# Four graph layers on eight cores: the second graph's row tiles looked at one tile sooner, and its transposed tiles asked for behind its first norms

## The chip, the cores and the metric

The kernel runs on all 8 cores of one Trainium2 chip. Each core works on two of the 16 graphs, and no core waits for another. A time is device microseconds of one execution, that of the slowest core; of several runs the median stands.

A core has five engines, each with its own queue of instructions that it works off in order: TensorE (PE in the rows; PEld is its loading of weights), VectorE (DVE), ScalarE (ACT), GpSimd (POOL) and SyncE (SP). An instruction waits at the head of its queue for semaphores that other engines or transfers (DMA) raise, and everything behind it in that queue waits too. Transfers are issued from SP's and POOL's queues.

## What is computed

Each graph has 1024 nodes with 256 features and a matrix `adj` of zeros and ones. Four layers follow each other, each of the form `x = layernorm(x + layer(x, adj))`:

```python
# layers 0 and 2
norm = (sum(|adj|, -1) + 1e-6) ** -0.5          # layer 2: sum(adj, -1)
f_hom = adj @ ((x @ theta) * norm) * norm
gate = sigmoid(x @ W_t + b_t)
out = elu(gate * f_hom + (1 - gate) * (x @ W_h))
# layer 1
h = x @ W.T;  A = adj / (sum(adj, -1) + 1e-9)
out = leaky_relu(c0 * h + c1 * A @ h + c2 * A @ A @ h + c3 * A @ A @ A @ h + b)
# layer 3
out = adj @ (x @ weight) + bias
```

## The kernel before

A step is one layer of one graph: step 0 is layer 0 of the first graph, step 1 is layer 0 of the second, and so on, eight steps in all (`ORDER`). A graph's 1024 rows are 8 tiles of 128 rows; two tiles make a pair. TensorE's float32 work is split into a high part and a remainder (`f_hi` and `f_lo`, `xt_hi` and `xt_lo`): ScalarE copies the high part out of PSUM, VectorE subtracts it to get the remainder.

`adj` is loaded twice for each graph. The transposed tiles (`adj`, from `in_adj_t`) feed the products. POOL issues them: for the first graph tile by tile, for the second in two halves of four tiles (2 MB each, `SECOND_LOADS`, `load_second`, L1251; the entry for n = 0 is empty). The row tiles (`stage_adj`, from `in_adj_rows`, 0.5 MB each) are there to be looked at only, and SP issues them into a ring of five places (L405): a place is free again when both looks at its last tile are over (`stage_free`, L396).

A row tile is looked at twice. ScalarE sums it (`degrees`, L744, the rows with line L751), which gives the degree of each node. VectorE tests it (`mask`, L961, lines L969 and L975): it collects any bits that a zero or a one does not have, to know whether the products may be done in the fast form. POOL makes norms from the degrees of a pair (`find_norms`, L1264). The table `LOOKS` (L71) says in which step, in which of its two parts (before the product or in it, False or True) and at which tile a row tile is looked at; ScalarE and VectorE read the same table.

A step of layer 0 has two parts. Before the product, for each tile t (`through_weights`, L479): TensorE multiplies the transposed x by two weights at once (line L504) and then by the gate's weight (the logits, L518). ScalarE copies `side` and `f_hi`, the latter with the norm of its tile; VectorE adds the gate's bias (`logits`, L1060, line L1065) and makes `f_lo` (L1072). There are three banks for the x products and two for the logits, so that TensorE's tile t waits for VectorE's `f_lo` of t - 3, and its logits for VectorE's logits of t - 2. The second tile's logits (t = 1) wait until VectorE has read the last tile of the product before, and the product's third block waits for the last logits.

In the product (`product`, L544) TensorE multiplies the transposed tiles by `f_hi` and `f_lo`, each a block of two matmuls. In step 1 three output tiles are begun together (`BEGUN_TOGETHER`): the blocks go over the eight row blocks m, and for each over the three output tiles; then the other five follow one by one. A row block needs its transposed tile and `f_lo` of its tile. Behind the product's tiles 3 to 6 TensorE transposes x of the next step, one pair at a time (`turn`, L445), into two banks: pair u waits until VectorE has made `xt_lo` of pair u - 2. VectorE mixes each tile of the product with the gate (`read_last`, L1098, line L1107; each second tile is followed by L1111), makes `xt_lo` of the pair that was turned (`turned`, L1005, line L1008), and adds x back and takes the statistics for the layer norm (`residual`, L1128, lines L1136 to L1159). POOL makes the deviations (`inverse_deviation`, L1290), with which ScalarE normalises (L822).

The rows of step 0's product and step 1's first part are the place of the change. There VectorE's order, in the loop at L1196 to L1216, is: test a row tile, mix a tile, make `xt_lo`, add x back; ScalarE's, at L897 to L922: sum a row tile, normalise, copy `xt_hi`, exponentials.

Of the kernel before, what the change touches and what calls it, by code (L numbers as in the profile page):

```python
# [69 lines left out]

LOOKS = ({(0, False, 0): [0, 1], (0, False, 1): [2, 3], (0, False, 2): [4], (0, False, 3): [5], (0, False, 4): [6],  # L71
          (0, False, 5): [7]},
         {(0, True, 5): [0], (0, True, 6): [1], (0, True, 7): [2], (1, False, 0): [3], (1, False, 1): [4],
          (1, False, 2): [5], (1, False, 3): [6], (1, False, 4): [7]})

BEGUN_TOGETHER = (3, 3, 2, 2, 2, 2, 2, 2)

# [58 lines left out]
def gnn_stack(nc, x, adj_rows, adj_t, weights, small, out):  # L136
# [9 lines left out]
    with ExitStack() as ctx:  # L146
# [6 lines left out]
        def sem(name):  # L153
            return ctx.enter_context(nc.semaphore(name))
# [62 lines left out]
        load_second = sem("load_second")  # L217
# [109 lines left out]
        def x_bank(step, t):  # L327
            return x_banks(step)[t % len(x_banks(step))]
# [27 lines left out]
        def looked_at(step, in_products, t):  # L356
            return [(STEPS[s], m) for s in range(SLOTS) for m in LOOKS[s].get((step.place, in_products, t), [])]
# [5 lines left out]
        def stage_of(s, m):  # L363
            n = PASSED.index((s, m))
            return n % STAGES, n // STAGES + 1
# [593 lines left out]
        def _(dve):  # L959

            def mask(step, m):  # L961
                r, count = stage_of(step.slot, m)

                dve.wait_ge(staged[r], 16 * count)
                tile = stage_adj[:, r, :].bitcast(I32)
                if m:

                    dve.wait_ge(dve_masked.sem, dve_masked.at(step, m))
                    nc.vector.scalar_tensor_tensor(odd_bits, tile, SIGN_OR_LOW_BITS, odd_bits, ALU.bitwise_and,  # L969
                                                   ALU.bitwise_or).then_inc(dve_masked.sem, 1)  # L970
                    return
                if step.slot:

                    dve.wait_ge(act_sums.sem, act_sums.at(step.before(), 1))
                nc.vector.tensor_scalar(odd_bits, tile, SIGN_OR_LOW_BITS, None,  # L975
                                        ALU.bitwise_and).then_inc(dve_masked.sem, 1)
# [198 lines left out]
            for step in FRONT:  # L1175
                before = step.before()
                for t in range(T):
                    for tile in looked_at(step, False, t):
                        mask(*tile)
                    if step.gated:  # L1180
                        logits(step, t)
                    else:
                        dve.wait_ge(pe_x.sem, pe_x.at(step, t + 1))
                    remainder(step, 0, t, x_bank(step, t)[:, 0:D], norm_of(step, t) if step.gated else 1.0)
                    if step.place == 3 and t == SUMS_AFTER:
                        take_sums(step)
                    if step.place == 0 and t == TURNED_FIRST - 1:
                        for u in range(TURNED_FIRST, PAIRS):
                            turned(step, u)
                    if before is not None and t in residual_places(step):  # L1190
                        residual(before, 2 + residual_places(step).index(t))
                if step.layer == 0:
                    find_flag(step)
                if step.place == 1:
                    take_sums(STEPS[2])
                for stage in range(step.last_stage + 1):  # L1196
                    if step.place == LATE_SPLIT and stage == 1:
                        split_weights(range(EARLY, MATRICES))
                    for t in range(T):
                        if step.layer == CHAIN and stage == 0 and t == 2:  # L1200
                            residual(before, 3)
                        if stage < step.last_stage:
                            chain_link(step, stage, t)
                            continue
                        for tile in looked_at(step, True, t):
                            mask(*tile)
                        if step.place == 1 and t in (0, 2):
                            residual(before, 2 + t // 2)
                        read_last(step, t)
                        if 3 <= t < 3 + PAIRS:  # L1210
                            if step.after().layer == LAST:
                                part(FINAL[0], t - 3)
                            else:
                                turned(step.after(), t - 3)
                        if t in (3, 5):
                            residual(step, t // 2 - 1)  # L1216
# [29 lines left out]
        def _(pool):  # L1246
# [92 lines left out]
            for step in FRONT:  # L1339
# [39 lines left out]
                    load_second(0)  # L1379
                if step.place == 1:  # L1380
                    inverse_deviation(before, 3)
                if step.place == 0:
                    load_second(1)
                inverse_deviation(step, 0)
                if step.place == 0:
                    find_norms(STEPS[1], 0)
                inverse_deviation(step, 1)
                if step.layer == CHAIN:
                    find_plain_norms(step)
# [59 lines left out]
```

## Time and profile before

| | us |
|---|---|
| median of 3 runs | 317.74 |
| lowest and highest run | 316.93, 328.55 |
| the profiled execution | 316.99 |
| its span on the slowest core | 315.2 |
| its span on the other cores | 312.6 to 315.1 |

| engine | busy us in the span | share |
|---|---|---|
| TensorE, matmuls | 292.4 | 93% |
| VectorE | 216.0 | 69% |
| ScalarE | 168.1 | 53% |
| GpSimd | 122.9 | 39% |

The busy shares are means over the whole span, and matmuls overlap each other, so that 93% is not TensorE at its peak. The transfers run in the first quarter: the page shows 266 to 363 GB/s from 8 to 71 us and next to nothing from then to the stores at the end. TensorE's granted clock is at its upper level throughout.

A row of a timeline reads: start in us from the beginning of the span, duration in us, engine, line, operation, what it writes and reads, count; in square brackets the idle time of the engine just before it, where there was some, and what ended it.

### The profile page before, as it was taken

How to read it: one execution, taken by the hardware profiler on the slowest of the kernel's cores; microseconds unless marked ns; L12 is line 12 of the kernel's file. 1: busy time of each engine (PE TensorE's matmuls, PEld its weight loads, DVE VectorE, ACT ScalarE, POOL GpSimd, SP SyncE). 2: the span in 40 equal slices, each digit the busy share in tenths (PEclk: the TensorE clock that was granted, in tenths of full speed). 3: DMA queues.
4: the chain of work that ended last, by engine and by line, in shares of the span. 5: the costliest groups of instructions: out<-in, count | busy, mean ns of one | idle time of the engine just before them, and what ended most of it. 6: DMA issues, size and time to landing. Idle time of an engine off the chain costs nothing.

```text
span 315.2 us, 5781 instructions; the slowest of 8 cores (312.6 to 315.2 us)
## 1 busy us (share of the span) xinstructions
PE 292.4 (93%) x2120; PEld 274.7 (87%) x2120; DVE 216.0 (69%) x475; ACT 168.1 (53%) x360; POOL 122.9 (39%) x213
## 2 busy tenths in 40 slices
PE   2599998899989899999999999999999999999990
PEld 1488897779989899999999999989998999788990
DVE  0698389778997774368764437684797659984483
ACT  2699648996756242124531202498368864644341
POOL 0163624327648400015840001434143322877653
PEclk9999999999999999999999999999999999999997
DMA  7999999991000000000000000000000000000042
GB/s 141 363 332 336 285 266 338 316 305 42 2 1 2 0 2 0 2 0 3 0 2 0 2 0 2 0 2 2 2 1 0 2 0 2 1 0 2 0 168 104
DMA packets 6846, 23.87 MB, mean 76 GB/s; under 512 B 672, under 2 KB 1056, under 8 KB 6560
## 3 DMA queue, kind: packets, MB, share of 16 engines
q1 hardware_dynamic: 4608, 15.08, 15.5%
q0 software_dynamic: 2208, 8.39, 8.4%
q8 instruction: 19, 0.31, 0.4%
q14 instruction: 11, 0.09, 0.1%
HBM read 21.37 MB, written 2.10 MB: 74 GB/s over the span
## 4 chain that ended last, share of the span: by engine, by line
PE 59%; DMA 15%; DVE 12%; ACT 4%; issue 4%; POOL 3%; SPq 2%; DVEq 0%; POOLq 0%; ACTq 0%
PE product_ps L571 33%; DMA stage_adj<-in_adj_rows 11%; PE product_ps L621 9%; PE x_ps L504 6%; DMA adj<-in_adj_t 4%; PE product_ps L504 2%; PE logit_ps L518 2%; PE product_ps L518 2%; PE turn_ps L461 2%; DVE y L1140 2%; DVE mixed L1107 2%; PE x_ps L657 1%; DVE y L1136 1%; ACT f_hi L751 1%; DVE f_lo L1072 1%
## 5 line engine op out<-in xcount | busy, mean ns | idle before, releaser
L571 PE MATMUL product_ps<-f_hi,adj 128*128 128x256 f32 x640 | 158.0, 287 | 2.1 <-DVE side L1086 1.1
L571 PE MATMUL product_ps<-f_lo,adj 128*128 128x256 f32 x640 | 155.1, 283 | 0.0
L571 PEld LDWEIGHTS product_ps<-f_hi,adj 128*128 128x128 f32 x640 | 122.6, 192 | 4.1 <-DVE side L1086 1.5
L571 PEld LDWEIGHTS product_ps<-f_lo,adj 128*128 128x128 f32 x640 | 122.7, 192 | 0.0
L1294 POOL TENSOR_SCALAR rstd<-mean_var 128x2 f32<-128x2 f32 x31 | 8.0, 259 | 125.5 <-DVE mean_var L1159 124.8
L822 ACT ACTIVATE x<-y,shift,rstd 128x256 f32<-128x256 f32 x62 | 33.8, 593 | 38.6 <-POOL shift L1300 38.6
L713 ACT ACTIVATE xt_hi<-turn_ps 128x512 fp32r<-128x512 f32 x24 | 14.0, 593 | 43.2 <-PE turn_ps L461 43.2
L1072 DVE SCALAR_TENSOR_TENSOR f_lo<-product_ps,norms,f_hi 128x256 fp32r<-128x256 f32 x40 | 19.2, 480 | 25.5 <-ACT f_hi L910 25.1
L910 ACT ACTIVATE f_hi<-product_ps,norms 128x256 fp32r<-128x256 f32 x32 | 14.5, 472 | 34.9 <-PE product_ps L571 34.9
L1086 DVE SCALAR_TENSOR_TENSOR side<-product_ps,norms,side 128x256 f32<-128x256 f32 x48 | 22.6, 474 | 9.7 <-PE product_ps L571 9.7
L504 PE MATMUL x_ps<-w_hi,xt_hi 128*128 128x512 f32 (+1 forms) x64 | 24.3, 379 | 4.1 <-DVE w_lo L1165 3.3
L621 PE MATMUL product_ps<-adj,f_hi 128*128 128x512 f32 (+1 forms) x80 | 26.6, 348 | 0.2 <-DVE f_lo L1014 0.2
L621 PE MATMUL product_ps<-adj,f_lo 128*128 128x512 f32 (+1 forms) x80 | 26.4, 347 | 0.0
L1298 POOL TENSOR_TENSOR rstd<-rstd,minus_half 128x2 f32<-128x2 f32 x31 | 23.4, 754 | 2.6
L504 PE MATMUL x_ps<-w_lo,xt_hi 128*128 128x512 f32 (+1 forms) x64 | 23.9, 374 | 0.0
L504 PE MATMUL x_ps<-w_hi,xt_lo 128*128 128x512 f32 (+1 forms) x64 | 23.8, 371 | 0.0
L1008 DVE TENSOR_TENSOR xt_lo<-turn_ps,xt_hi 128x512 fp32r<-128x512 f32 x24 | 16.3, 684 | 8.6 <-ACT xt_hi L713 8.6
L1107 DVE SCALAR_TENSOR_TENSOR mixed<-product_ps,norms,gate 128x256 f32<-128x256 f32 x32 | 14.8, 475 | 10.3 <-PE product_ps L571 10.3
L461 PE MATMUL turn_ps<-identity,x 128*128 128x128 f32 x96 | 15.0, 285 | 6.2 <-DMA x<-in_x 6.1
L1287 POOL TENSOR_TENSOR side<-side,stage_adj 128x512 f32<-128x512 f32 x12 | 16.0, 1336 | 10.1 <-ACT gate L804 10.1
L751 ACT ACTIVATE f_hi<-stage_adj 128x1024 fp32r<-128x1024 f32 x16 | 17.1, 1067 | 4.9 <-DMA stage_adj<-in_adj_rows 4.9
L1072 DVE SCALAR_TENSOR_TENSOR f_lo<-x_ps,norms,f_hi 128x256 fp32r<-128x256 f32 x24 | 11.6, 482 | 10.7 <-ACT f_hi L847 10.4
(144 smaller groups left out, 607.1 us busy)
## 6 DMA issues: line engine op xcount, KB each, us to landing
stage_adj<-in_adj_rows SPq DMA_DIRECT2D x16, 512.0 KB, 10.8
adj<-in_adj_t POOLq DMA_DIRECT2D x8, 512.0 KB, 10.7
adj<-in_adj_t POOLq DMA_DIRECT2D x2, 2048.0 KB, 15.6
x<-in_x SPq DMA_DIRECT2D x4, 512.0 KB, 7.2
stage_adj<-in_weights SPq DMA_DIRECT2D x1, 1024.0 KB, 7.3
out<-x SPq DMA_DIRECT2D x1, 1024.0 KB, 3.9
out<-x SPq DMA_DIRECT2D x3, 256.0 KB, 3.1
gate<-in_weights SPq DMA_DIRECT2D x1, 512.0 KB, 8.1
```

The source lines that it names most:

```text
L461: last = nc.tensor.transpose(turn_ps[u % 2][:, k, t * P:(t + 1) * P], xs[s][:, 2 * u + t, k * P:(k + 1) * P], identity[:, :])
L504: last = nc.tensor.matmul(x_bank(step, t)[:, 0:width * D], x_part[:, k, tile], w_part[:, k, first:first + width, :], start=n == 0, stop=n ...
L571: last = nc.tensor.matmul(product_bank(step, stage, t), block, f, start=(m == 0 and part is f_hi), stop=(m == T - 1 and part is f_lo))
L621: last = nc.tensor.matmul(unit_bank(step, i)[:, at:at + width], f, block, start=(m == 0 and part is f_hi), stop=(m == T - 1 and part is f_lo))
L751: nc.scalar.activation(unread, stage_adj[:, r, :].rearrange("p (t d) -> p t d", d=D), ACT.Abs, accum_out=sums[:, step.slot, 0, m:m + 1]).t ...
L822: last = nc.scalar.activation(xs[step.slot][:, t, :], y_buffer(step, u)[:, t % 2, :], ACT.Identity, scale=rstd[:, t:t + 1], bias=shift[:, ...
L1008: nc.vector.tensor_tensor(xt_lo[:, :, at], turn_ps[u % 2][:, :, :], xt_hi[:, :, at].bitcast(F32), ALU.subtract).then_inc(dve_xt.sem, 1)
L1072: nc.vector.scalar_tensor_tensor(f_lo[:, b, t, :], source, scale, f_hi[:, b, t, :].bitcast(F32), ALU.mult, ALU.subtract).then_inc(dve_f.se ...
L1086: nc.vector.scalar_tensor_tensor(side[:, t, :], source, norms[:, s, CONV + stage + 1, t:t + 1], side[:, t, :], ALU.mult, ALU.add).then_inc ...
L1107: nc.vector.scalar_tensor_tensor(mixed[:, u % 2, t % 2, :], source, norm_of(step, t), gate[:, t, :], ALU.mult, ALU.mult).then_inc(dve_last ...
L1287: nc.gpsimd.tensor_tensor(pair(side, u), pair(side, u), rest(step, u), ALU.mult).then_inc(pool_gate.sem, 1)
L1298: nc.gpsimd.tensor_tensor(at, at, minus_half[:, 0:2], ALU.pow).then_inc(pool_rstd.sem, 1)
```

## The change

Three edits. The table of looks moves every look at the second graph's row tiles one tile of work sooner, on both engines. VectorE, in the product, mixes a tile first and tests a row tile behind it. POOL asks for the first half of the second graph's transposed tiles behind that graph's first norms, where it did so ahead of a deviation of the first graph.

```diff
-         {(0, True, 5): [0], (0, True, 6): [1], (0, True, 7): [2], (1, False, 0): [3], (1, False, 1): [4],
-          (1, False, 2): [5], (1, False, 3): [6], (1, False, 4): [7]})
+         {(0, True, 4): [0], (0, True, 5): [1], (0, True, 6): [2], (0, True, 7): [3], (1, False, 0): [4],
+          (1, False, 1): [5], (1, False, 2): [6], (1, False, 3): [7]})
...
-                        for tile in looked_at(step, True, t):
-                            mask(*tile)
                         if step.place == 1 and t in (0, 2):
                             residual(before, 2 + t // 2)
                         read_last(step, t)
+                        for tile in looked_at(step, True, t):
+                            mask(*tile)
                         if 3 <= t < 3 + PAIRS:
...
-                if step.place == 0:
-                    load_second(1)
                 inverse_deviation(step, 0)
                 if step.place == 0:
                     find_norms(STEPS[1], 0)
+                    load_second(1)
                 inverse_deviation(step, 1)
```

ScalarE's code is not edited: it takes a look at the head of a tile, ahead of the copy of `xt_hi`.

## Rows read from the trace of the kernel before

**Rows 1.** the view of the cores: span and mean granted clock

```profile
core 5: 312.6 us, clock 0.995
core 6: 315.2 us, clock 0.995
```

**Rows 2.** chain of waits, core 6: start us, us, what

```profile
47.04 13.40 DMA stage_adj<-in_adj_rows
...
63.54 1.04 ACT f_hi L751 x2
...
71.64 4.77 PE product_ps L571 x38
```

**Rows 3.** timeline of core 5, TensorE, 53 to 69 us

```profile
53.91 0.38 PE L518 MATMUL product_ps<-w_hi,xt_hi 128*128 128x256 f32 x1 [1.37 <-DVE mixed L1107]
...
56.10 0.39 PE L518 MATMUL logit_ps<-w_hi,xt_hi 128*128 128x256 f32 x1
...
68.13 0.38 PE L571 MATMUL product_ps<-f_hi,adj 128*128 128x256 f32 x1
```

**Rows 4.** timeline of core 6, TensorE, 54 to 72 us

```profile
54.58 0.39 PE L518 MATMUL product_ps<-w_hi,xt_hi 128*128 128x256 f32 x1 [1.36 <-DVE mixed L1107]
...
56.77 0.39 PE L518 MATMUL logit_ps<-w_hi,xt_hi 128*128 128x256 f32 x1
...
62.08 0.39 PE L518 MATMUL logit_ps<-w_hi,xt_hi 128*128 128x256 f32 x1 [0.84 <-DVE gate L1065]
...
65.88 0.47 PE L504 MATMUL x_ps<-w_hi,xt_hi 128*128 128x512 f32 x1 [0.61 <-DVE f_lo L1072]
...
71.02 0.39 PE L571 MATMUL product_ps<-f_hi,adj 128*128 128x256 f32 x1 [0.22 <-DVE gate L1065]
```

**Rows 5.** DMA, core 6, 42 to 46 us; last number: us from issue to landing

```profile
DMA packets 320, 1.17 MB, mean 292 GB/s; under 512 B 35, under 2 KB 35, under 8 KB 319
...
q1 hardware_dynamic: 319, 1.15, 98.7%
...
adj<-in_adj_t POOLq DMA_DIRECT2D x1, 2048.0 KB, 18.4
```

**Rows 6.** timeline of core 6, GpSimd, 41 to 52 us

```profile
41.85 0.86 POOL L1261 DMA_DIRECT2D adj<-in_adj_t  x1 [3.49 <-DMA x<-in_x]
...
49.87 0.23 POOL L1269 TENSOR_SCALAR norms<-sums 128x2 f32<-128x2 f32 x1 [2.89 <-ACT f_hi L751]
50.18 0.71 POOL L1272 TENSOR_TENSOR norms<-norms,minus_half 128x2 f32<-128x2 f32 x1
```

**Rows 7.** DMA, core 6, 54 to 62 us

```profile
DMA packets 765, 2.61 MB, mean 326 GB/s; under 512 B 77, under 2 KB 77, under 8 KB 764
```

**Rows 8.** timeline of core 6, ScalarE, 43 to 47 us

```profile
43.14 0.60 ACT L713 ACTIVATE xt_hi<-turn_ps 128x512 fp32r<-128x512 f32 x1 [0.57 <-PE turn_ps L461]
45.81 1.06 ACT L751 ACTIVATE f_hi<-stage_adj 128x1024 fp32r<-128x1024 f32 x1 [2.08 <-DMA stage_adj<-in_adj_rows]
...
46.87 0.58 ACT L713 ACTIVATE xt_hi<-turn_ps 128x512 fp32r<-128x512 f32 x1
```

**Rows 9.** timeline of core 6, VectorE, 44 to 57 us

```profile
44.98 0.48 DVE L1107 SCALAR_TENSOR_TENSOR mixed<-product_ps,norms,gate 128x256 f32<-128x256 f32 x1
45.38 0.68 DVE L1008 TENSOR_TENSOR xt_lo<-turn_ps,xt_hi 128x512 fp32r<-128x512 f32 x1
45.98 0.68 DVE L975 TENSOR_SCALAR abs_adj<-stage_adj 128x1024 int32<-128x1024 int32 x1
...
56.30 0.42 DVE L1065 TENSOR_TENSOR gate<-logit_ps,constants 128x256 f32<-128x256 f32 x1
```

**Rows 10.** timeline of core 6, VectorE, two tests of the first graph in a row

```profile
16.81 2.54 DVE L969 SCALAR_TENSOR_TENSOR abs_adj<-stage_adj,abs_adj 128x1024 int32<-128x1024 int32 x2
```

**Rows 11.** timeline of core 5, VectorE

```profile
55.63 0.42 DVE L1065 TENSOR_TENSOR gate<-logit_ps,constants 128x256 f32<-128x256 f32 x1
```

**Rows 12.** timeline of core 5, ScalarE

```profile
42.97 1.05 ACT L751 ACTIVATE f_hi<-stage_adj 128x1024 fp32r<-128x1024 f32 x1
```

## The prediction, made before the changed kernel was built or run

> **What bounds the kernel now.** I read the views in this order: the cores, the chain of waits, then the timelines of one stretch. The cores come first, because the time is that of the slowest: spans run from 312.6 us on core 5 to 315.2 on core 6 [rows 1], and the profiled execution took 316.99 us, 1.8 more than its longest span. (The median shown, 317.74, is of three runs; the faster two are 316.93 and 317.74, so repeats differ by 0.8 us.)
>
> The chain of waits on core 6 shows where the change can act. Up to 71 us TensorE does not set the pace. The chain runs through a row tile of the second graph that was asked for at 47.04 us and took 13.40 us to land, and through the looks behind it [rows 2]. Core 5 starts the third block of the second graph's product at 68.13 us [rows 3], core 6 at 71.02 us [rows 4], and their spans differ by 2.6 us [rows 1]. So what is late at 71 us is late at the end, one for one, and nearly all that the cores differ by is made before it. I therefore work out one number: the start of that third block.
>
> TensorE's timeline on core 6 between the two products has four waits: 1.36, 0.84, 0.61 and 0.22 us, all released by VectorE [rows 4]. The 1.36 is the second tile's logits, which need the bank of the last mixed tile; core 5 has that wait too, at 53.91. It does not have the next two: from the third tile's logits at 56.10 to the third block at 68.13 it needs 12.03 us [rows 3], core 6 from 56.77 to 71.02 needs 14.25. So core 6 loses up to 0.84 + 0.61 + 0.22 = 1.67 us to rows that come late; the rest is VectorE's order.
>
> **The change, part by part.** I number the second graph's row tiles r0 to r7.
>
> *The transposed load asked for later.* Now its first half (2 MB) lands 18.4 us after it is issued at 41.85 us [rows 5, 6]. Behind the first norms it goes out when r1 has been looked at on ScalarE, near 48.7 (below), plus about 1 us for the norms (0.31 us from 49.87, then 0.71 [rows 6]): near 49.9, 8 us later. From 42 to 46 us SP's queue moved 319 of the 320 packets, at 292 GB/s [rows 5]: the load's first 4 us moved nothing, so r0, which lands at 45.8, lands then in either kernel. With both queues the traffic is 326 GB/s [rows 7]. Alone, SP's 0.5 MB tiles take 1.8 us each at 292 GB/s, so r2 to r5 land every 1.8 us behind r1 (47.5), r5 near 54.7 where the chain has it at 60.44 [rows 2]. That frees the waits of 0.84 to 0.22 us: at most -1.67 us. r7 is asked for when r2 has been looked at, near 55, with at most r6 ahead of it; 1 MB at half of 326 GB/s is 6.4 us, so it is there at 61.4, and its look stands where r6's stands now, at 63.54 [rows 2]. Hidden.
>
> Queued behind the load on POOL are the deviations of the first graph's second pair. What uses them on ScalarE runs just ahead of that 63.54, ten us later, so the 0.86 us of issuing [rows 6] costs nothing; without that cover it would cost 0.9.
>
> *Looks one tile sooner.* The number of looks is the same on both engines; what counts is what each stands in front of. ScalarE now copies the second turned pair at 43.14, and r0 only comes at 45.81 [rows 8]. In the changed kernel that copy runs behind r0's look, as the third copy does now, at 46.87 [rows 8], and VectorE's remainder of the pair, now at 45.38 [rows 9], starts at 47.5. Ahead of it VectorE has only the fifth mixed tile (44.98) and r0's test (0.60), so it stands idle for 1.5 us. TensorE's last transposes wait for the same pair and come 1 us late; that is hidden, as TensorE then waits longer for VectorE's last mixed tile.
>
> From 47.5 VectorE has no gap up to the first logits. Today that stretch, from the remainder at 45.38 to the logits at 56.30, is 10.92 us and holds the tests of r0 to r3 [rows 9]. Now r0's is done ahead of it and r4's is added: 10.92 - 0.60 (45.98 to 46.58 is that step) + 1.27 (two tests in a row take 2.54 [rows 10]) = 11.6 us. First logits: 47.5 + 11.6 = 59.1.
>
> TensorE's third logits wait until the first are read: now 56.30 + 0.42, and a start at 56.77 [rows 4, 9]; then 59.1 + 0.42 + 0.05 = 59.6. Behind that point the rows are in time and the looks are one fewer, so I take core 5's 12.03 us: 59.6 + 12.0 = 71.6, against 71.02.
>
> *Mixing before testing.* With the looks moved, a test ahead of each mix would put four tests before the last mixed tile; the exchange leaves three there, as now. That keeps the wait of 1.36 us from growing by another 1.2. It is no gain over today.
>
> *Sum on core 6.* From the third logits on, 12.03 us in place of 14.25: -2.2. r4's test in place of r0's ahead of the first logits: +0.7. Chain begun at 47.5 in place of 45.38: +2.1. Together +0.6: 71.6. On a core whose r0 is there in time, as on core 5, only r4's test is added ahead of logits on which TensorE waits at once (logits at 55.63 [rows 11], TensorE at 56.10): +1.3, span 312.6 to 313.9. Core 6 goes to 315.8, and a core like core 5 would have to be at 314.5 now to pass it. The time is 316.99 + 0.6 = 317.6 us.
>
> A rule speaks against the change too. The Trainium skill, "SBUF — State Buffer", section "Who interferes with whom" and the warning under "SBUF: two separate sides", says that a load issued from GpSimd can be held up while VectorE, in some forms of its instructions, keeps the port through which the load's descriptors are written. The trace agrees only so far that the load's first 4 us brought no traffic [rows 5]; whose doing that is, no row shows. By this rule the load's first phase, moved among VectorE's tests, could take longer; that would be a way into rival 3, whose numbers do not come from it.
>
> **Rivals.**
>
> 1. *The rows' relief wins.* For it: 13.40 us for one row tile, and TensorE's later waits. It needs r0 before VectorE is through with the fifth mix (45.4), so that the pair is not held. Then the remainder starts at 45.98 instead of 47.5: third block at 70.1, time 316.1; if ScalarE's saved look covers r4's test too, the full -1.67 gives 315.3. Against it: r0 had no load beside it, and still came at 45.8.
>
> 2. *r0 later still.* ScalarE began r0's look at 42.97 on core 5 [rows 12] and at 45.81 on core 6 [rows 8], so executions can differ by 1 us on the last core. Each us costs a us: 318.6 at one.
>
> 3. *The transposed tiles come late (slower).* Place: the fifth row block of the product, ten blocks behind the third, each two matmuls of 0.126 us (38 take 4.77 [rows 2]): 71.6 + 2.5 = 74.1 us. First half: 49.9 + 18.4 = 68.3, in time for 70.9. Second half, behind it on the same queue: 2 MB at 292 to 326 GB/s is 6.4 to 7.2 us, so 74.7 to 75.5. This bound is crude, as the first half's 18.4 us were shared with row tiles, yet it passes 74.1; from there every us costs one, and at 2 us over the time is 319.6. Against it: 8 us at 292 instead of 326 GB/s put back only 0.3 MB, 1 us of traffic; all is loaded near 70 now, so it would be near 71.
>
> 4. *It does nothing*: 317.0, within the forecast's range.
>
> **Chances.** Forecast, 316.8 to 318.4 us: 0.52. Relief, 315.3 to 316.8: 0.25. r0 later: 0.13. Transposed tiles late: 0.10. The range 315.6 to 319.2 leaves out the end of the relief and most of the last. 2% is 6.3 us, about what a measurement of this kernel can tell from no change. All waits of TensorE in the stretch add up to 3.0 us, so a gain over 2% has 0.02; a loss over 2% needs the transposed tiles over 5 us late: 0.03.
>
> **What the profile would show.** Right: r2 to r5 landing about 1.8 us apart; ScalarE's second copy behind r0's look; VectorE idle ahead of that pair's remainder on the slow cores; two tests in a row, and first logits near 59 on core 6 and near 57 on core 5; no gap on TensorE behind the third logits; spans closer together, the fast cores up by 1.3 us. Wrong: a TensorE wait for a transposed tile (rival 3), gaps behind the third logits (then ScalarE paces), or third blocks before 70.5 on every core (rival 1).

## The result, and the profile after

The changed kernel takes 319.76 us (median of 6 runs, 318.72 to 320.78) where the kernel before, run beside it, takes 317.44 (median of 6): ratio 1.008, 95% interval 1.0056 to 1.0103. One run of the kernel before (328.55 us) fell into a slower state of the chip and is left out of the ratio. By the bound of 2% this is no change, but it is a loss of 1.8 to 3.3 us, and it lies above the range that was given. The profiled execution took 320.6 us, with core 4 as the slowest; in the five other runs of the changed kernel the slowest were cores 6, 0, 2, 5 and 6, so what follows for core 4 is one execution's case of something that can befall any core.

The cores of the changed kernel, span and granted clock, answering to [rows 1]:

```profile
core 3: 313.0 us, clock 0.993
core 4: 318.8 us, clock 0.994
...
core 6: 316.1 us, clock 0.990
```

Core 6, on which the prediction was worked out, is at 316.1 (forecast 315.8). Core 4 is the slowest, 4.9 us over its span before. So the table has every core, each cell before → after, in us: when r0 landed, when the third block of the second graph's product began, when its last transposed tile landed, and the span.

| core | r0 landed | third block | last transposed tile | span |
|---|---|---|---|---|
| 0 | 45.1 → 45.3 | 70.8 → 71.6 | 69.6 → 74.2 | 315.1 → 315.7 |
| 1 | 43.4 → 44.0 | 69.5 → 70.3 | 67.7 → 72.1 | 313.8 → 314.7 |
| 2 | 44.0 → 46.3 | 69.4 → 72.3 | 68.2 → 75.1 | 313.3 → 316.4 |
| 3 | 45.3 → 40.8 | 69.5 → 69.0 | 69.4 → 70.6 | 313.6 → 313.0 |
| 4 | 45.7 → 46.5 | 69.7 → 72.3 | 68.6 → 76.4 | 313.9 → 318.8 |
| 5 | 42.4 → 44.2 | 68.1 → 71.3 | 66.8 → 73.6 | 312.6 → 315.4 |
| 6 | 45.8 → 45.3 | 71.0 → 71.7 | 70.1 → 74.5 | 315.2 → 316.1 |
| 7 | 42.8 → 44.2 | 68.9 → 70.6 | 67.8 → 74.4 | 312.9 → 316.7 |

Two things are to be seen. The third block begins 1.5 us later on the mean (69.6 → 71.1). Part of that is r0, which lands elsewhere in each execution; compared at a like r0 it is 1.3 us (43.4 to 44.3: 69.5 → 70.7) and 1.7 us (45 and later: 70.3 → 72.0). And the last transposed tile lands 1.2 to 7.8 us later on every core. On cores 4 and 7 TensorE waits for it, and those two spans grow by more than their third block does.

TensorE's timeline of core 6 after, answering to [rows 4]:

```profile
55.57 0.39 PE L518 MATMUL product_ps<-w_hi,xt_hi 128*128 128x256 f32 x1 [1.80 <-DVE mixed L1107]
...
59.09 0.58 PE L518 MATMUL logit_ps<-w_hi,xt_hi 128*128 128x256 f32 x1 [0.48 <-DVE gate L1065]
...
71.68 0.39 PE L571 MATMUL product_ps<-f_hi,adj 128*128 128x256 f32 x1
```

The waits of 0.84, 0.61 and 0.22 behind the third logits are gone; from there to the third block it is 12.59 us (14.25 before). The third logits come at 59.09 (56.77 before), and nothing behind them waits. That it is not 12.03, as on core 5 before (and 11.97 to 12.21 on the seven other cores after), is TensorE's clock. The table by stretches of core 6 (from and to, us; busy us and instructions of TensorE, its weight loads, VectorE, ScalarE, GpSimd; granted clock; DMA share, GB/s):

```profile
54.00:56.40 2.40, 0.83 (x7) 0.84 (x8) 2.37 (x5) 2.40 (x6) 2.07 (x4) 1.00 0.99 256
56.40:60.50 4.10, 3.62 (x14) 2.63 (x13) 4.00 (x6) 3.23 (x8) 3.29 (x4) 0.58 1.08 306
60.50:72.00 11.50, 11.46 (x68) 9.93 (x66) 8.01 (x17) 10.49 (x29) 2.20 (x3) 1.00 1.05 310
```

Behind a stretch in which TensorE was busy 0.83 of 2.40 us, with the wait of 1.80, the granted clock fell to 0.58 in the mean over 4.1 us, most of it at the lower of its two levels (1.2 GHz). Before, no core fell there; after, core 6 alone did. Why the first logits, and with them the third, come late is in VectorE and ScalarE of core 6, answering to [rows 8, 9, 10]; first VectorE's timeline, then ScalarE's:

```profile
45.57 0.68 DVE L975 TENSOR_SCALAR abs_adj<-stage_adj 128x1024 int32<-128x1024 int32 x1
46.96 0.69 DVE L1008 TENSOR_TENSOR xt_lo<-turn_ps,xt_hi 128x512 fp32r<-128x512 f32 x1 [0.70 <-ACT xt_hi L713]
...
56.15 2.55 DVE L969 SCALAR_TENSOR_TENSOR abs_adj<-stage_adj,abs_adj 128x1024 int32<-128x1024 int32 x2
58.62 0.42 DVE L1065 TENSOR_TENSOR gate<-logit_ps,constants 128x256 f32<-128x256 f32 x1
```

```profile
45.29 1.06 ACT L751 ACTIVATE f_hi<-stage_adj 128x1024 fp32r<-128x1024 f32 x1 [2.53 <-DMA stage_adj<-in_adj_rows]
...
46.35 0.58 ACT L713 ACTIVATE xt_hi<-turn_ps 128x512 fp32r<-128x512 f32 x1
```

ScalarE waits 2.53 us for r0 and only then copies the pair, VectorE makes that pair's remainder at 46.96 (45.38 before), and two tests in a row stand ahead of the first logits.

Now core 4. Its chain of waits (start us, us, what) runs through a row tile, as core 6's did in [rows 2], but here it is r0; from there it runs through ScalarE and VectorE to POOL and the transposed load:

```profile
36.36 10.16 DMA stage_adj<-in_adj_rows
...
46.54 1.15 ACT f_hi L751 x2
...
54.46 0.22 POOL rstd L1294
...
57.65 0.07 POOL norms L1272
...
59.15 17.19 DMA adj<-in_adj_t
...
76.48 2.65 PE product_ps L571 x20
```

The last link is the second half of the transposed tiles: issued at 59.15, landed at 76.35, with TensorE waiting. Core 4's POOL shows what the issue stood behind, answering to [rows 6]:

```profile
51.98 0.87 POOL L1261 DMA_DIRECT2D adj<-in_adj_t  x1
54.46 0.22 POOL L1294 TENSOR_SCALAR rstd<-mean_var 128x2 f32<-128x2 f32 x1 [1.61 <-DVE mean_var L1159]
54.74 1.10 POOL L1295 TENSOR_SCALAR shift<-mean_var 128x2 f32<-128x2 f32 x1
...
57.65 1.53 POOL L1272 TENSOR_TENSOR norms<-norms,minus_half 128x2 f32<-128x2 f32 x1
59.15 0.85 POOL L1261 DMA_DIRECT2D adj<-in_adj_t  x1
```

And the transfers of core 4, answering to [rows 5, 7]; from 52 to 56 us, from 56 to 60, and from 66 to 76.4 us:

```profile
DMA packets 179, 0.66 MB, mean 165 GB/s; under 512 B 18, under 2 KB 18, under 8 KB 179
```

```profile
q0 software_dynamic: 305, 1.25, 107.3%
q1 hardware_dynamic: 4, 0.02, 1.3%
...
adj<-in_adj_t POOLq DMA_DIRECT2D x1, 2048.0 KB, 17.2
stage_adj<-in_adj_rows SPq DMA_DIRECT2D x1, 512.0 KB, 8.5
```

```profile
q0 software_dynamic: 471, 1.86, 57.0%
q1 hardware_dynamic: 177, 1.09, 28.0%
...
stage_adj<-in_weights SPq DMA_DIRECT2D x1, 1024.0 KB, 10.0
```

Three things stand behind the late tiles here. From 52 to 56 us the transfers ran at 165 GB/s, where the kernel before had 359 on this core in the same stretch: SP's ring of five places had run dry and the load, asked for at 51.98, had hardly begun (26 packets of its queue up to 56 us). The second request went out at 59.15 (56.69 before on this core), behind a deviation that waits for VectorE's mean. And from 66 us the second half shared the engines with the late weights, 1 MB that SP asks for once all looks are done. In the middle stretch, behind the 2 MB load, SP's queue moved 4 packets of 309: r7, asked for at 55.86, sent its first one at 59.70. From then on the two queues shared; from 60 to 64.4 us they moved 185 (POOL's) and 190 (SP's). Which of the first two things cost what was not tried apart; late_hold below tries the third.

The product on core 4 then takes 20.06 us from its third block at 72.31 to its last matmul at 92.37; on cores 0, 2 and 5 it takes 17.5 to 17.8. TensorE's wait for the tile, 1.20 us ahead of 76.48, explains half of the 2.5. The rest is read from VectorE's and POOL's timelines: first core 4's VectorE and POOL, then core 0's.

```profile
80.07 1.78 DVE L1111 TENSOR_TENSOR mixed<-mixed,side 128x512 f32<-128x512 f32 x1
...
80.01 1.29 POOL L1287 TENSOR_TENSOR side<-side,stage_adj 128x512 f32<-128x512 f32 x1
```

```profile
77.92 0.69 DVE L1111 TENSOR_TENSOR mixed<-mixed,side 128x512 f32<-128x512 f32 x1
...
79.97 0.43 DVE L1154 BATCH_NORM_STATS2 stats<-y 128x6 f32<-128x256 f32 x1
...
80.00 1.29 POOL L1287 TENSOR_TENSOR side<-side,stage_adj 128x512 f32<-128x512 f32 x1
```

POOL multiplies at 80.0 us on both cores. On core 0 VectorE is then at its statistics, and nothing is stretched. On core 4 VectorE, late by the wait, meets the multiply with an add of two SBUF operands, and that add takes 1.78 us instead of 0.69. On core 7 it is the add at L1140, 1.66 us. VectorE is behind TensorE in this stretch, and TensorE waits for it once more, now for `xt_lo`:

```profile
90.11 0.63 PE L461 MATMUL turn_ps<-identity,x 128*128 128x128 f32 x4 [0.79 <-DVE xt_lo L1008]
```

That such an add and a multiply on POOL shut each other out is a rule of the Trainium skill, "SBUF — State Buffer", section "Who interferes with whom": a VectorE instruction with two SBUF inputs contends with a GpSimd instruction that reads SBUF. The trace agrees, 1.78 against 0.69 us.

So a late tile does not cost what TensorE waits for it. In the profiled executions of all kernels of this document there are 18 cores on which TensorE waits 0.24 us or more for a transposed tile (up to 1.61). On every one of them one VectorE instruction of this kind, beside POOL's multiply, takes 1.36 to 1.81 us, and TensorE waits 0.77 to 0.81 us for `xt_lo` later. From the third block to the end they need 245.8 to 247.0 us, where the 94 other cores need 243.5 to 245.3 (mean 244.2) and show neither. Core 1 of load_only (below) waits 0.24 us and loses 1.8; core 7 there waits 0.16 us and loses nothing. It is a step of some 2 us. No run moved the multiply itself, so that the meeting causes the step rests on this agreement and the rule.

### The profile page after: what moved, and what is told of

It is laid out like the page before. It is cut to its first block, busy times and chain, and to the rows that moved or that the text cites. A ratio compares the mean times of both kernels' runs of the same rounds, so it can differ in the third digit from the quotient of the medians.

```text
span 318.8 us, 5781 instructions; the slowest of 8 cores (313.0 to 318.8 us)
## 1 busy us (share of the span) xinstructions
PE 292.4 (92%) x2120; PEld 274.8 (86%) x2120; DVE 216.7 (68%) x475; ACT 168.1 (53%) x360; POOL 123.7 (39%) x213
## 4 chain that ended last, share of the span: by engine, by line
PE 57%; DMA 16%; DVE 13%; issue 4%; POOL 4%; ACT 3%; SPq 1%; DVEq 0%; POOLq 0%; ACTq 0%
PE product_ps L571 32%; DMA adj<-in_adj_t 9%; PE product_ps L621 8%; DMA stage_adj<-in_adj_rows 6%; PE x_ps L504 6%; PE product_ps L504 2%; DVE y L1140 2%; PE logit_ps L518 2%; PE product_ps L518 2%; DVE mixed L1107 2%; PE turn_ps L461 2%; DVE y L1136 1%; ACT f_hi L751 1%; PE x_ps L657 1%; DVE xt_lo L1008 1%
## 5 line engine op out<-in xcount | busy, mean ns | idle before, releaser
L1294 POOL TENSOR_SCALAR rstd<-mean_var 128x2 f32<-128x2 f32 x31 | 7.2, 234 | 136.1 <-DVE mean_var L1159 135.5
L713 ACT ACTIVATE xt_hi<-turn_ps 128x512 fp32r<-128x512 f32 x24 | 14.0, 593 | 45.7 <-PE turn_ps L461 45.7
L461 PEld LDWEIGHTS turn_ps<-identity,x 128*128 128x128 f32 x96 | 11.6, 147 | 8.4 <-issue 7.3
```

Source lines behind the costliest of these rows:

```text
L461: last = nc.tensor.transpose(turn_ps[u % 2][:, k, t * P:(t + 1) * P], xs[s][:, 2 * u + t, k * P:(k + 1) * P], identity[:, :])
```

## The experiments

Two costs were in question: the looks, one tile sooner, which make the third block late, and the transposed load, asked for later, which makes its tiles late. Intervals are 95%, each against the kernel before on the same chip. Where the weights are held, the profile's line numbers behind that edit are two higher.

**load_back: the looks and the exchange alone.** The first half is asked for at its old place.

```diff
+                if step.place == 0:
+                    load_second(1)
                 inverse_deviation(step, 0)
                 if step.place == 0:
                     find_norms(STEPS[1], 0)
-                    load_second(1)
```

> The changed kernel, with the first half of the second graph's transposed tiles asked for at the old place (ahead of the first deviation); looks one tile sooner and mixing before testing stay. Theory 1 (two costs: the load moved makes the transposed tiles late, and the looks one tile sooner make the product's third block late): no TensorE wait for a transposed tile, but r2 to r4 land late again (51 to 57 us) and their looks now stand earlier, so third blocks come at 72 to 74 us on the cores with late rows; 318 to 320 us. Theory 2 (all of the loss is the transposed tiles): third blocks at 71 and no wait, 317.0 to 317.5 us.

Measured: 320.17 us, ratio 1.0079 (1.0053 to 1.0104). The last tiles land at 65.7 to 70.9 us and nothing waits for them. But the row tiles are late again (r4 lands at 51.8 to 57.4), and the third blocks come at 69.1 to 74.3. TensorE's waits on core 0 show the old pattern behind a later start:

```profile
56.03 0.39 PE L518 MATMUL product_ps<-w_hi,xt_hi 128*128 128x256 f32 x1 [1.81 <-DVE mixed L1107]
...
66.26 0.50 PE L504 MATMUL product_ps<-w_hi,xt_hi 128*128 128x512 f32 x1 [0.72 <-DVE f_lo L1072]
...
69.31 0.47 PE L504 MATMUL x_ps<-w_hi,xt_hi 128*128 128x512 f32 x1 [0.60 <-DVE f_lo L1072]
...
74.27 0.39 PE L571 MATMUL product_ps<-f_hi,adj 128*128 128x256 f32 x1
```

(On this core the granted clock also fell, to 0.50 from 58 to 60 us; on the other seven it did not.) So the looks with the exchange, without the load, cost as much as the whole change, and all of it at the third block (mean 71.6; 69.6 before).

**load_only: the load alone.** The kernel before, with `load_second(1)` behind `find_norms`, as in the change.

> The kernel before, with only the load moved behind the second graph's first norms; looks and order as before. Theory 1: third blocks 1 to 1.5 us sooner on late cores (69.5 to 70.5 us), as the rows have the queue to themselves, but the second half of the transposed tiles lands at 73 to 75 us and TensorE waits for it at the fifth row block on some cores: 316.5 to 318 us. Theory 2 (all of the loss is the transposed tiles): the same lateness as in the changed kernel, 318.7 to 320.5 us. A third one (VectorE's order alone made the loss, the tiles' wait is an accident of one execution): 315.3 to 316.2 us.

Measured: 321.48 us, 1.0119 (1.0096 to 1.0143), worse than every theory had it. Without the earlier looks the ring's places come free later, and r6 and r7 are asked for behind the 2 MB load: r6 lands at 59 to 63.7, r7 at 63.7 to 68.3. Transfers of core 0, 52 to 56 us, then ScalarE's look at r7 and TensorE's first wait for a transposed tile:

```profile
DMA packets 28, 0.10 MB, mean 26 GB/s; under 512 B 3, under 2 KB 3, under 8 KB 28
```

```profile
68.36 1.06 ACT L751 ACTIVATE f_hi<-stage_adj 128x1024 fp32r<-128x1024 f32 x1 [2.65 <-DMA stage_adj<-in_adj_rows]
```

```profile
77.99 0.36 PE L571 MATMUL product_ps<-f_hi,adj 128*128 128x256 f32 x1 [1.05 <-DMA adj<-in_adj_t]
```

The queues stand nearly empty for 4 us (26 GB/s), and then all is late at once. On cores 0, 1, 3 and 6 TensorE waits for a tile, with the step of 2 us. Each edit alone costs as much as both together or more; the likely reason, not tried by itself, is that the sooner looks spare the rows part of the starving and the later load spares the looks part of their waits.

**late_hold: the late weights out of the way.** The changed kernel, in which SP asks for the 1 MB of late weights only when all transposed tiles are there. Only the transfer that shares the engines with the last tiles is moved.

```diff
+            sp.wait_ge(*adj_there(1, T - 1))
             sp.dma_start(late_weights...)
```

> The changed kernel, with the late weights (1 MB, issued on SP behind the last look) held until all transposed tiles of the second graph are there. Theory 1a (the second half is late because it shares its last 8 us with the late weights): it lands 1.5 to 3 us sooner, at 72 to 74 us, TensorE's wait for it goes, 317.5 to 318.5 us. Theory 1b (it is late because it is issued late and the queues ran empty before): it lands at 73.5 to 76 us as in the changed kernel, 319 to 320.5 us.

Measured: 318.65 us, 1.0042 (1.0024 to 1.0061). The last tiles land at 69.6 to 73.1 and TensorE waits for none on any core; the third blocks stay at 70.5 to 72.0; spans are 314.5 to 316.1. On core 4 the second half lands 13.1 us after its issue (17.2). On no core does an add of VectorE meet POOL's multiply near 80 us; the adds there take 0.69 us everywhere. So the wait for the tiles, with what follows from it, is about half of the loss (1.008 to 1.0042, some 1.2 us; the intervals overlap by 0.0005), and the third block is the other half.

**tests_first: the exchange undone.** The changed kernel with the test ahead of the mix again.

```diff
+                        for tile in looked_at(step, True, t):
+                            mask(*tile)
                         read_last(step, t)
-                        for tile in looked_at(step, True, t):
-                            mask(*tile)
```

> The changed kernel with its third edit undone: VectorE tests a row tile ahead of the mix again, looks and load as changed. By the order worked out for VectorE, the last mixed tile comes 1.2 us later and so do the second tile's logits, but the third tile's logits wait for the first ones to be read, which are no later: the product's third block stays where it is (70.3 to 72.3 us), and the time is that of the changed kernel, 319 to 320.5 us. Rival (the exchange carries its 1.2 us to the end): third blocks 1.2 us later, 320.3 to 321.5 us.

Measured: 319.82 us, 1.0065 (1.0041 to 1.009), not to be told from 1.008. The second tile's logits wait 2.44 to 2.94 us on every core, where the changed kernel has 1.37 to 1.81. And that wait does more than the sum had for it: on five of the eight cores (0, 2, 3, 6, 7) the granted clock falls behind it. Core 6's table by stretches, columns as above:

```profile
56.50:57.40 0.90, 0.00 (x0) 0.00 (x0) 0.90 (x2) 0.90 (x3) 0.87 (x1) 0.89 1.10 305
57.40:64.00 6.60, 6.15 (x21) 5.38 (x22) 6.56 (x12) 6.15 (x16) 4.37 (x6) 0.50 1.04 331
```

On those five TensorE itself brings the third logits 1.5 to 2.3 us behind the first (0.5 elsewhere), and the mean third block comes at 72.2 instead of 71.1. On the other three (1, 4, 5) TensorE waits for a tile. So the exchange does work, at the third block: it keeps TensorE's wait short and, on most cores, its clock up. At the end it does not show: the slowest core is then core 6, late by its rows and its clock (r0 at 46.4, third block at 74.7, no wait for a tile, span 319.0), where in the changed kernel it is core 4, late by its tiles (318.8).

**hold_front: the tests out of the third logits' way.** late_hold, in which VectorE in the second graph's first part reads the logits and makes the remainder first and tests a row tile behind them.

```diff
-                    for tile in looked_at(step, False, t):
-                        mask(*tile)
                     ...
                     remainder(step, 0, t, ...)
+                    for tile in looked_at(step, False, t):   # second graph
+                        mask(*tile)
```

> The changed kernel with the late weights held (318.65 us before) and, in the second graph's first part, VectorE's tests behind each tile's logits and remainder rather than ahead of them. Theory A (r4's test ahead of the first logits costs the 1.2 to 1.3 us): first logits 1.2 us sooner, third blocks 0.6 to 1 us sooner, 317.7 to 318.1 us. Theory B (the last row tile r7, which lands at 63 to 64.5 us behind the transposed load, holds the third block whatever the order): first logits 1.2 us sooner, third blocks unchanged within 0.2, 318.4 to 318.9 us.

Measured: 319.22 us, 1.0047 (1.003 to 1.0064): no gain over late_hold, and above the ranges of both theories. The first logits do come sooner (54.7 to 58.2 us), but r7 lands at 61.9 to 65.1 on five cores, and where the logits are sooner than it, it holds what follows. TensorE of core 1, where r7 was there at 60.6, and of core 2, where it came at 65.1:

```profile
56.28 0.38 PE L520 MATMUL logit_ps<-w_hi,xt_hi 128*128 128x256 f32 x1
...
68.27 0.39 PE L573 MATMUL product_ps<-f_hi,adj 128*128 128x256 f32 x1
```

```profile
58.68 0.37 PE L520 MATMUL logit_ps<-w_hi,xt_hi 128*128 128x256 f32 x1
...
67.55 0.47 PE L506 MATMUL x_ps<-w_hi,xt_hi 128*128 128x512 f32 x1 [1.60 <-DVE f_lo L1074]
...
72.52 0.39 PE L573 MATMUL product_ps<-f_hi,adj 128*128 128x256 f32 x1
```

12.0 us against 13.8 from the third logits to the third block. Core 1's span is 312.2, core 2's 316.8.

**hold_split: the first half in two loads.** late_hold with 1 MB behind the first norms and 1 MB behind the second, so that a smaller request stands before r7 and the second one goes out behind it.

```diff
-SECOND_LOADS = ((0, 0), (0, 4), (4, 8))
+SECOND_LOADS = ((0, 0), (0, 2), (2, 4), (4, 8))
...
                         load_second(2)
+                        load_second(3)
```

> The changed kernel with the late weights held (318.65 us before) and the first half of the transposed tiles issued as two loads of 1 MB, the second one behind the second norms, when all row tiles have been asked for. Theory B (r7 is late because the 2 MB load behind which it is asked for keeps it from the engines): r7 lands 1.5 us or more sooner, near 60 to 62 us, third blocks 0.2 to 0.7 us sooner, 317.8 to 318.4 us. Theory C (r7's lateness has nothing to do with the size of the load): r7 at 63 to 64.5, time unchanged or later by what the last transposed tiles are late.

Measured: 318.41 us, 1.0031 (1.0011 to 1.0051). r7 lands at 57.1 to 60.9 (63.1 to 64.6 in late_hold). The two queues of core 4 from 56 to 60 us, beside the 305 and 4 packets above:

```profile
q0 software_dynamic: 187, 0.70, 72.2%
q1 hardware_dynamic: 122, 0.48, 31.3%
```

r7's first packet now comes 1.0 to 2.3 us after its request on the seven cores where r6 had landed by then (3.5 to 4.2 in the changed kernel), and the third logits to the third block take 12.0 us on six cores (late_hold: up to 12.8). On cores 4 and 5 the granted clock falls behind a wait of 1.8 us, and core 4, at 317.0, is the slowest. In time the kernel cannot be told from late_hold: r7 had cost little there (up to 0.8 us, on core 3).

**split_front and split_front_copy: both, and then r0's hold too.** split_front is hold_split with hold_front's order. split_front_copy also looks at r0 behind the copy and the remainder of the second pair:

```diff
-                        for tile in looked_at(step, True, t):
-                            degrees(*tile)
+                        if (step.place, t) != (0, 4):
+                            for tile in looked_at(step, True, t):
+                                degrees(*tile)
...
+                                if (step.place, t) == (0, 4):
+                                    for tile in looked_at(step, True, t):
+                                        degrees(*tile)
```

> The changed kernel with the late weights held, the first half of the transposed tiles in two loads of 1 MB, and VectorE's tests behind each tile's logits and remainder in the second graph's first part. Both limits are lifted at once (r7 late, r4's test ahead of the first logits), so if each hid the other, third blocks come 0.6 to 1 us sooner than with either alone, near 70.5 us on late cores, unbroken from the third logits on (12.0 us): 317.2 to 317.9 us. If the order of the tests did not matter: 318.2 to 318.8 us, as with the loads split alone (318.41).

> The run split_front with one more edit: r0 is looked at behind the copy (ScalarE) and the remainder (VectorE) of the second turned pair. If the pair held behind r0 costs what was worked out (up to 1.5 us of idle VectorE on cores with a late r0), first logits come 0.5 to 1 us sooner on such cores and the spread of the cores shrinks: 316.6 to 317.3 us. If that wait is hidden: as split_front.

Measured: split_front 318.49 us, 1.0044 (1.0027 to 1.0061); split_front_copy 318.49, 1.0032 (1.0003 to 1.0062). Of the 1.5 us that the third block came later, 0.9 are gone (split_front at 69.0 to 71.5, mean 70.2; 71.1 in the changed kernel, 69.6 before), and the time is no better for it than late_hold. TensorE of core 7 in split_front:

```profile
70.88 0.38 PE L573 MATMUL product_ps<-f_hi,adj 128*128 128x256 f32 x1
...
74.77 0.36 PE L573 MATMUL product_ps<-f_hi,adj 128*128 128x256 f32 x1 [0.92 <-DMA adj<-in_adj_t]
```

The product starts sooner and meets the transposed tiles, which land at 70.5 to 74.6; cores 1, 4 and 7 wait, and on each of them VectorE's add at L1142 (L1140 before) takes 1.66 us against 0.69 beside POOL's multiply, as in the changed kernel. In split_front_copy it is so on cores 0, 4, 5 and 7. What the order gives, the late tiles take.

**Other places for the load.** Four kernels keep the old looks. load_mid asks for the first half behind the first deviation; mid_hold is load_mid with the weights held; mid_split is that with 1 MB behind the deviation and 1 MB behind the second pair's norms; early_split asks for 1 MB at the old place and 1 MB behind the first norms, with nothing held.

```diff
-                if step.place == 0:
-                    load_second(1)
                 inverse_deviation(step, 0)
                 if step.place == 0:
+                    load_second(1)
                     find_norms(STEPS[1], 0)
```

> The kernel before, with the load moved only behind the first deviation (issue near 47 us where before it is 41.85 and in the changed kernel 50 to 52); looks and order as before. If the loss comes from the queues running empty between r5 and the load: no empty stretch here, transposed tiles all there by 72 us, no TensorE wait, third blocks at 69.5 to 70.5 us, 315.5 to 316.8 us. If any move of the load makes the second half late: 317.5 us or more.

> The kernel before with the load behind the first deviation (the run with the load moved only that far gave 318.18 us) and the late weights held until all transposed tiles are there. There no product waited for a transposed tile, so holding the weights back should move nothing: 317.3 to 318.3 us; it would be 0.5 us or more faster only if the weights took room from the row tiles, which they can't, as they are asked for behind the last look.

> The kernel before (looks at their old tiles, tests first) with the first half of the transposed tiles in two loads of 1 MB, the first one behind the first deviation and the second one behind the second norms, and the late weights held. Against mid_hold (317.83 us): r6 and r7 land at 57 to 62 us where there they took until 60 to 66, third blocks 0.5 to 1 us sooner (69.5 to 70.5 us on late cores), and the last transposed tile lands near 72 us, about when it is needed: 316.3 to 317.3 us, so faster than the kernel before by 0.1 to 0.4% if the tiles are in time. If the last tiles come late: 317.5 to 318.5 us.

> The kernel before (looks and order as before, weights not held) with the first half of the transposed tiles in two loads of 1 MB: the first one at the old place, ahead of the first deviation, the second one behind the second graph's first norms. If it is the empty stretch of the queues that made every later load come late, there is none here: the last transposed tile lands by 71 us, no TensorE wait for it, and r2 to r5 still come 1 to 2 us sooner than before, so third blocks 0.3 to 1 us sooner on late cores: 316.2 to 317.2 us (0.1 to 0.4% faster). If any transposed byte asked for later comes later by as much: last tile at 72 to 75 us and 317.5 to 318.5 us.

| kernel | median us | ratio (interval) | last transposed tile lands |
|---|---|---|---|
| load_mid | 318.18 | 1.0009 (0.9984 to 1.0034) | 67.7 to 74.1 |
| mid_hold | 317.83 | 1.0005 (0.9984 to 1.0025) | 67.3 to 73.2 |
| mid_split | 318.07 | 1.0019 (0.9996 to 1.0042) | 69.7 to 72.5 |
| early_split | 317.71 | 0.9997 (0.9969 to 1.0025) | 67.9 to 76.0 |

None can be told from the kernel before, and none reaches the gain that was hoped for (load_mid was expected 1 to 2 us faster). With early_split core 5 has TensorE waiting 1.6 us for a tile at 76.1 and ends at 317.9, while cores 0, 6 and 7 end at 312.6 to 313.3. The 1 MB left at the old place did not keep the queues full there: from 54 to 57 us core 5 moved 111 GB/s. So this run does not tell the empty stretch from the later request. In all four the latest of the cores' last tiles lands behind the 70.1 us of the kernel before. No version here beats the kernel before.

## Why the prediction was wrong

**What held.** The prices for one core did. From VectorE's remainder of the first turned pair to the third block, the cores whose rows were in time (1, 2, 5, 7) needed 27.3 us before and 28.6 to 28.8 after: the +1.3 of the forecast. On core 6 the sum nearly came out: first logits 58.6 (forecast 59.1), the waits behind the third logits gone, third block at 71.68 (forecast 71.6), span 316.1 (forecast 315.8). The agreement at the third block is partly luck: the first logits were 0.5 us early, and 0.56 us were lost to the clock, which the sum did not have. r2 to r5 landed every 1.3 us, better than the 1.8 given.

**First failed step: one core stood for eight.** "On a core whose r0 is there in time, as on core 5, only r4's test is added", and "a core like core 5 would have to be at 314.5 now to pass". The relief of 2.2 us was core 6's own: its rows had cost it 1.67 us. Core 4 had r0 as late (45.73 before) but no such waits: 12.0 us from its third logits to its third block, before and after. The same sum on it has no relief: +0.7 + 2.1 = +2.8. From the remainder of its first pair to its third block it went from 27.3 to 30.1 us, +2.8, and core 4, 1.3 us below core 6 before, passed it. A core with a late r0 and rows in time was the case that the prediction did not price. Nor is a core's r0 its own: core 5's landed at 42.4 us before and at 44.2 after, core 3's at 45.3 and 40.8. That was rival 2's point, put at 1 us for the last core only. The third block so made late is about half of the loss, as late_hold shows. Rival 1, third blocks before 70.5 on every core, was true of cores 1 and 3 alone.

**Second failed step: rival 3 was argued away.** "8 us at 292 instead of 326 GB/s put back only 0.3 MB, 1 us of traffic", so the last tile would be near 71. It landed at 70.6 to 76.4. The crude bound beside it, 74.7 to 75.5 against a need at 74.1, was the better number. Rival 3's price, 319.6, is nearly the time that came, but by luck: only half of the loss came by its way. The sum of bytes took the rate to fall from 326 to 292 GB/s. Core 6's table by stretches, before and then after, has the fall later and deeper:

```profile
50.00:60.00 10.00, 8.64 (x49) 7.09 (x48) 8.97 (x16) 8.60 (x19) 5.42 (x9) 1.00 1.07 356
```

```profile
50.00:60.00 10.00, 7.71 (x37) 5.87 (x36) 9.65 (x17) 9.13 (x20) 7.38 (x11) 0.85 0.90 245
```

111 GB/s less for 10 us is 1.1 MB, at the 310 GB/s that followed 3.6 us of traffic, for the 1 us of the text. That is the ring run dry while the load has hardly begun (core 4: 165 GB/s from 52 to 56 us). Two more terms were not in the sum. "Queued behind the load on POOL ... costs nothing" looked at the deviations alone; the second load stands in that queue too, and went out 1.4 us later on the mean of the cores (56.4 → 57.8), 2.5 on core 4. And of the late weights nothing was said; with them held (late_hold) no core waited for a tile. And "from there every us costs one" was the wrong price for a late tile: a wait of 0.24 us cost 1.8, one of 1.20 cost 2.5. What the empty stretch and the later issue cost each was not tried apart.

**Third: r7 "there at 61.4".** It landed at 60.2 to 64.4 us, on seven cores past 62.5. The sum gave it half of the rate from its request on; but its first packet came only 3.5 to 4.2 us after the request, and half of the rate from then on. The size was wrong; "hidden" held on core 6, where nothing waits behind the third logits, and r7 cost up to 0.8 us in late_hold and up to 1.8 where the logits came sooner, in hold_front.

**Fourth: the exchange "keeps the wait of 1.36 us from growing by another 1.2".** tests_first has that growth, 1.37 to 2.49. But the term left out what a longer wait does to TensorE's clock, and the wait grew in the changed kernel too, to 1.80 on cores 4 and 6.

**The way into rival 3 that was weighed** shows no sign. It was the hold-up of a load issued from GpSimd, by the Trainium skill, "SBUF — State Buffer", section "Who interferes with whom"; here the load's first packet came 2.1 to 3.0 us after its issue in the changed kernel and 4.0 to 4.9 before. What that section says of a VectorE instruction with two SBUF inputs came in at the other end of rival 3, where a late tile pushed VectorE's add onto POOL's multiply (1.78 against 0.69 us).

## What to carry to other kernels

Where every core runs the same program for itself, work a change out on each core that is within the change's price of the slowest, not on the slowest alone: a relief counts only where the wait is, a price counts everywhere. Ask too what a short wait sets off behind it: here 0.24 us of waiting for a tile cost 1.8. A transfer that is asked for later is not hidden because its bytes fit: look at whether the queues stay full until its packets come, what else stands behind it in the issuing queue, and which transfer of no hurry will run beside its end. Holding back that last one is the cheap part of the cure.

## What was not expected of the hardware

- A row tile that SP asked for while a 2 MB load from POOL was under way sent its first packet 3.5 to 4.2 us later; with the load in two parts of 1 MB it was 1.0 to 2.3 us. Once it had begun, the two queues shared about evenly (core 4 of the changed kernel, 60 to 64.4 us: 185 and 190 packets). Why the first packet waits longer beside the larger request was not tried.
- The granted clock of TensorE fell behind one wait of the second tile's logits and not behind another of the same length: in tests_first behind 2.50 us on core 0 and not behind 2.49 and 2.50 on cores 1, 4 and 5; in the changed kernel behind 1.80 us on core 6 and not behind 1.81 on core 4. With waits of about 1.4 us no core of the kernels before and after fell.
- A VectorE add of two SBUF operands (128x512) takes 1.36 to 1.81 us instead of 0.69 when it meets a POOL multiply, which takes 1.28 to 1.77 itself. Near 80 us it happened on all 18 cores on which TensorE waited 0.24 us or more for a tile, and on no other. POOL's small instructions stretch likewise: the deviation's second step took 1.10 us on core 4 (54.74 us), where the kernel before has 0.22, and the norms behind it 1.53 instead of 1.24; that is part of the second load's delay. Whether it was VectorE there was not tried apart.
